# The routing weights of the top-2 layers, read in two halves of four experts

### What is the reference?

```python
logits = xt @ gate_w.T
scores = jax.nn.softmax(logits.astype(jnp.float32), axis=-1)
top_vals, idx = jax.lax.top_k(scores, K)                 # K = 2 of E = 8
weights = jnp.take_along_axis(scores, idx, axis=1)
xs = xt[:, None, :] * weights[:, :, None]
for e in range(E):
    mask = (idx == e).astype(x.dtype)
    h = jax.nn.silu(jnp.einsum('tkd,hd->tkh', xs, w1[e]) + b1[e])
    x2 = jnp.einsum('tkh,dh->tkd', h, w2[e]) + b2[e]
    x3 = jnp.einsum('tkd,hd->tkh', xs, w3[e]) + b3[e]
    y = y + jnp.sum(x2 * x3 * mask[:, :, None], axis=1)
z = jax.nn.silu(xt @ sw1.T) * (xt @ sw2.T) @ sw3.T
return (y + z).reshape(B, S, D)
```

### What was edited?

Each read is issued as two, experts 0 to 3 and then experts 4 to 7, 1024 KB each. Each half of each slot has a semaphore of its own, and `scale` waits at expert 0 and at expert 4.

```diff
-            stored, gB_in = st.semaphore("stored", 16), [st.semaphore(f"gB{s}_in", 16) for s in range(2)]
+            stored, gB_in = st.semaphore("stored", 16), [[st.semaphore(f"gB{s}_in{q}", 16) for q in range(2)] for s in range(2)]
...
                         t = 4 * n
-                        src = route[t // TL, :, t % TL * P:t % TL * P + N2]
-                        sync.dma_start(gB[n % 2][:], src.unsqueeze(0).broadcast_to([P, NE, N2])).then_inc(gB_in[n % 2].sem, 16)
+                        for q in range(2):
+                            e = slice(NE // 2 * q, NE // 2 * q + NE // 2)
+                            src = route[t // TL, e, t % TL * P:t % TL * P + N2]
+                            sync.dma_start(gB[n % 2][:, e, :], src.unsqueeze(0).broadcast_to([P, NE // 2, N2])).then_inc(gB_in[n % 2][q].sem, 16)
...
                     def scale(i, s, e):
                         n = 2 * i + s
-                        if e == 0:
-                            vec.wait_ge(gB_in[s].sem, gB_in[s].now(i))
+                        if e % (NE // 2) == 0:
+                            sig = gB_in[s][2 * e // NE]
+                            vec.wait_ge(sig.sem, sig.now(i))
                         ago(vec, h_ps, n, e - 1 if e >= 4 else e - 3)
```

### What did one profiled run look like?

One profiled execution on the slowest core, in us unless ns is written; L12 is line 12 of the kernel. 1 busy time (PEld: TensorE's weight loads), 2 busy tenths in 40 slices (PEclk: granted clock), 3 DMA queues, 4 the chain that ended last, 5 costly groups with the idle time before them and its releaser, 6 DMA issues. The chain is left out here.

```text
span 5568.9 us, 150206 instructions
## 1 busy us (share of the span) xinstructions
PE 4883.0 (88%) x60328; PEld 3315.6 (60%) x60328; DVE 3366.0 (60%) x6450; ACT 2020.4 (36%) x3674; POOL 530.4 (10%) x482
## 2 busy tenths in 40 slices
PE   5999959989959999999999979997888888857997
PEld 2555544446644457888888857784444444436786
DVE  4655558878858875555555554444666666664444
ACT  2444424446624444444444422222222222222222
POOL 2444400002200000000000000000111111110000
PEclk9999969999969999999999969998999999977999
DMA  2000014320025430000000000000000000000001
GB/s 78 0 0 0 0 43 80 75 46 1 0 38 81 79 76 0 0 0 0 0 0 0 0 0 0 0 0 19 20 20 20 20 20 20 20 10 0 0 0 30
DMA packets 72591, 111.26 MB, mean 20 GB/s; under 512 B 7280, under 2 KB 36176, under 8 KB 71888
## 3 DMA queue, kind: packets, MB, share of 16 engines
q1 hardware_dynamic: 71552, 105.63, 9.0%
q10 hardware_dynamic: 720, 0.67, 0.0%
HBM read 82.07 MB, written 4.72 MB: 16 GB/s over the span
## 5 line engine op out<-in xcount | busy, mean ns | idle before, releaser
L1484 DVE SCALAR_TENSOR_TENSOR large_f<-large_qk_ps,large_e 128x512 f32<-128x512 f32 x257 | 177.8, 692 | 437.6 <-ACT large_e L1444 437.6
L1331 PE MATMUL large_o_ps<-large_v,large_A 128*128 128x65 f32 x3072 | 395.6, 278 | 4.1
L1331 PEld LDWEIGHTS large_o_ps<-large_v,large_A 128*128 128x128 f32 x3072 | 362.1, 191 | 38.3 <-issue 10.8
L499 ACT ACTIVATE latent_probs<-latent_ring 128x1024 f32<-128x1024 f32 x192 | 186.1, 1021 | 222.0 <-PE latent_ring L386 222.0
L1495 DVE TENSOR_TENSOR large_A<-large_scores,large_mask 128x768 f32<-128x768 f32 x256 | 242.9, 949 | 7.3 <-PE large_scores L1331 7.3
L584 DVE TENSOR_REDUCE latent_part<-latent_ring 128x8 f32<-128x1024 f32 x132 | 154.9, 1215 | 148.3 <-PE latent_ring L362 148.3
L1331 PE MATMUL large_scores<-large_f 64*128 64x256 f32 (+1 forms) x2048 | 238.2, 349 | 0.0
L1331 PEld LDWEIGHTS large_scores<-large_f 64*128 64x128 f32 x2048 | 181.3, 186 | 86.1 <-issue 74.3
L1442 ACT ACTIVATE large_neg<-large_qk_ps 128x512 f32<-128x512 f32 x257 | 153.4, 597 | 217.1 <-PE large_qk_ps L1331 217.1
L1953 PE MATMUL delta_wide_bank<-delta_xT,delta_wtap 128*128 128x512 f32 x408 | 212.1, 653 | 19.4 <-DVE delta_outs L2343 16.5
L1453 ACT COPY large_yT<-large_yT_ps 128x256 f32<-128x256 f32 x256 | 95.3, 372 | 357.0 <-PE large_yT_ps L1392 357.0
(11 more groups left out here) (475 smaller groups left out, 11489.6 us busy)
## 6 DMA issues: line engine op xcount, KB each, us to landing
ffn_b_gB<-ffn_b_route SPq DMA_DIRECT2D x16, 2048.0 KB, 15.6
ffn_d_gB<-ffn_d_route SPq DMA_DIRECT2D x16, 2048.0 KB, 15.8
delta_prod<-delta_v_f SPq DMA_DIRECT2D x272, 70.0 KB
weights_in_turn<-F_w_dram SPq DMA_DIRECT2D x2, 2048.0 KB, 10.2
out_dram<-x SPq DMA_DIRECT2D x1, 4096.0 KB, 15.9
consts<-const_dram ACTq DMA_DIRECT2D x1, 514.5 KB, 3.6
weights_in_turn<-B_w1T_dram SPq DMA_DIRECT2D x1, 512.0 KB, 3.6
weights_in_turn<-B_w3T_dram SPq DMA_DIRECT2D x1, 512.0 KB, 4.3
```

The lines of the kernel that those rows point to most:

```text
L499: act.activation(probs[u][:, 8 * p:8 * p + 8, :], pair(T_SLOT[u][p]), ACT.Exp, scale=SCALE).then_inc(expd.sem, 1)
L1331: return pe.matmul(out, lhsT, rhs, start=start, stop=stop, **k)
L1484: vec.scalar_tensor_tensor(f[:, p % 2, :], QK[:], 0.0, e[:, p % 2, :], ALU.max, ALU.add).then_inc(f_ready.sem, 1)
```

### How fast was the old version?

| | before |
|---|---|
| time, median of 3 runs (lowest to highest) | 5576.12 us (5575.97 to 5577.95) |
| the profiled execution: its own time, its span | 5570.62 us, 5568.9 us |
| busy: PE, DVE, ACT, POOL | 4883.0, 3366.0, 2020.4, 530.4 us |
| mean granted TensorE clock | 0.937 |
| broadcast reads, first top-2 layer (`ffn_b`) | 16 of 2048 KB, 15.6 us to landing |
| broadcast reads, second top-2 layer (`ffn_d`) | 16 of 2048 KB, 15.8 us to landing |

### What was predicted before the run?

TensorE was taken to bound the steady loop, with each layer's first read exposed. Two layers at 6.5 us each save 13 us, less some 0.5 us for semaphores and issues, giving 5563.5 us, range 5560 to 5571 us.

### Faster or slower?

The edit hardly moved the run time (-0.19%).

| | before | after |
|---|---|---|
| time, median of 20 runs each (lowest to highest) | 5576.82 us (5567.57 to 5584.08) | 5567.15 us (5556.53 to 5581.16) |
| ratio to before, 95% interval | | 0.9981 (0.9975 to 0.9987) |
| the profiled execution: its own time, its span | 5570.62 us, 5568.9 us | 5575.90 us, 5574.2 us |
| main stage of the first top-2 layer (ffn_b) | 450.9 us | 444.8 us |
| main stage of the second top-2 layer (ffn_d) | 450.7 us | 446.1 us |

The ratio times 5576.82 us is a gain of 10.6 us (7.2 to 13.9 us by the interval). The last two rows are worked out here: from the small memset that GpSimd does first, behind the barrier, to the start of the layer's last residual addition. Together the two stages took 10.7 us less in the traced execution, which agrees with the measured gain; one trace of each kernel can't show more than that.

A forecast was written before the change was run, and what follows sets the result against it.

The forecast's parts named there:

- Nothing else in the meantime: Start of each top-2 layer: nothing else runs between the first read's issue at 784.92 and VectorE's first scaling at 800.49.
- Only the first read counts, the loop doesn't: Steady loop: TensorE busy 387.87 of 388 us, two slots hide the 15.6 us landing, so split and extra wait don't matter.
- The queue serves the halves in order: Exposed first read: a queue serves reads mostly in order, since two issued back to back landed after 15.6 and 26.4 us.
- the rival in which the queue mixes the halves: Exposed reads: first half lands hardly before 15.6 us, smaller transfers cost some 0.5 us; about 5577 us, no separate chance given.
- The second half is there in time: Wait at expert 4: its scaling moves from 809.79 to 803.3, the second half lands by about 801, so it is met.
- the gain for each layer: Earlier VectorE start behind each layer's first read: 5.4 us by the two landings, 7.0 us at 150 GB/s, 6.5 likely.
- The clock: TensorE's start in each layer: clock already at 0.50 in 791 to 793 and stays, so no gain or loss.
- The deduction for semaphores and issues: Whole kernel: some 0.5 us lost for two more semaphores to clear and 32 more issues.
- within 0.2%: Outcome case for the whole kernel's time: within 0.2% of before, chance 0.34.

### Why was the prediction right, and where it was too high?

**The main cause.** The kernel became 10.6 us faster because the first routing read of each of the two top-2 layers was exposed, and VectorE can now start when half of it has landed: 9.8 us after the issue in both layers instead of 15.6 and 16.0 us. Three kernels show it. With only the first read of each layer split, the gain was there (ratio 0.9974, 0.9963 to 0.9984); with all others split and the first whole it was not (1.0004, 0.9996 to 1.0013); with all reads in halves but the start tied to both halves it was not either (1.0003, 0.9994 to 1.0011). A fourth goes further the same way: with the first read in quarters VectorE starts 6.2 us after the issue in both layers, and the kernel is 19.5 us faster (12.3 to 26.8 us).

**Nothing else in the meantime.** The prediction said that nothing else runs between the issue of the exposed read and the first scaling. That was not quite so: in the kernel before, TensorE still worked on products that need no routing weights, until 787.4 us in the first layer, and ScalarE until 788.1 us, with the issue at 784.92 us. VectorE stood idle all the while, and from then on all engines did, until 800.49 us. This work ends within 3.1 us of the issue, before even a quarter of a read has landed, so it changes nothing in the sum.

**Only the first read counts, the loop doesn't.** The prediction took TensorE as the bound in the loop and the other reads as hidden. This held: from the first partial sum to the last residual addition a layer took 422.3 to 422.5 us in all traces, with and without the split.

**The queue serves the halves in order.** The prediction read this from two reads issued one right behind the other in the kernel before, which landed after 15.6 and 26.4 us. It held: half a read lands after 9.8 us, and where the start was tied to both halves they were there after 15.4 us in the first layer. So the rival in which the queue mixes the halves, and the first lands hardly before 15.6 us, falls. The page "DMA: Bandwidth & Descriptors" of the Trainium skill, section "Two DMAs through the same engine are not ordered", says that descriptors within one queue of one DMA engine start in order, but that an earlier one need not have finished writing when a later one completes. No run here shows single descriptors; each half has its own semaphore, so the kernel doesn't build on their order.

**The second half is there in time.** Expert 4 was forecast to be scaled 9.3 us after expert 0, behind the landing of the second half. It was scaled 9.0 us after it in the first layer and 10.1 us after it in the second, without idle time in front.

**The term that was mis-sized** is the gain for each layer. The prediction put it between 5.4 us (from the distance of the two landings) and 7.0 us (half a read at the 150 GB/s of a window) and took 6.5 us; it was 5.8 us in the first layer and 6.2 us in the second, 12.0 us in place of 13 us. The distance of the two landings was the better ruler than the rate in a window. That distance was taken a little short besides: the second of the two reads was issued 0.4 us after the first (785.3 and 784.9), so the landings lay some 11.2 us apart, which is 5.6 us for half a read. The page "DMA: Bandwidth & Descriptors" of the Trainium skill, section "Anatomy of one DMA — SWDGE (gpsimd) path", has a fit for DMAs that GpSimd issues: 2.0 us and the bytes at 436 GB/s. Taken for half a read, which SyncE issues here, that would be an estimate of 4.4 us to landing. The traces show 9.8 us, and they decide.

**The clock.** The prediction said that TensorE would start as slowly as before, with no gain or loss. The first part held: the granted clock was 0.50 when TensorE started again, in both layers of all six traces. But how long it stays there differs from start to start. TensorE's instructions at the start of the second layer, before (start us, us; `x2` is a pair of products of 128x512 in one row):

```profile
1643.24 2.08 PE L840 MATMUL ffn_d_x_ps<-ffn_d_xs,weights_in_turn 128*128 128x512 f32 x2 [15.75 <-DVE ffn_d_hz L937]
...
1645.11 1.65 PE L842 MATMUL ffn_d_h_ps<-ffn_d_xs,weights_in_turn 128*128 128x512 f32 x2
...
1646.59 1.02 PE L840 MATMUL ffn_d_x_ps<-ffn_d_xs,weights_in_turn 128*128 128x512 f32 x2
```

and after:

```profile
1631.49 2.08 PE L842 MATMUL ffn_d_x_ps<-ffn_d_xs,weights_in_turn 128*128 128x512 f32 x2 [9.59 <-DVE ffn_d_hz L940]
1633.36 1.92 PE L844 MATMUL ffn_d_h_ps<-ffn_d_xs,weights_in_turn 128*128 128x512 f32 x2
1635.07 1.91 PE L842 MATMUL ffn_d_x_ps<-ffn_d_xs,weights_in_turn 128*128 128x512 f32 x2
1636.78 1.32 PE L844 MATMUL ffn_d_h_ps<-ffn_d_xs,weights_in_turn 128*128 128x512 f32 x2
1637.93 1.02 PE L849 MATMUL ffn_d_z_ps<-ffn_d_h,weights_in_turn 128*128 128x512 f32 x2
```

A pair takes 1.9 us at 1.2 GHz and 1.02 us at 2.4 GHz. Before, TensorE was at full speed 3.4 us after its start (1646.59 - 1643.24), in the kernel after it was so only 6.4 us after its start (1637.93 - 1631.49). So from the first scaling to the first partial sum it took 8.1 us before and 9.5 us after, and 1.4 of the 6.2 us were lost again in this one execution, where the prediction's sum had put nothing. An early start does not always bring this: with only the first read split, which starts the layer just as early, it was 8.1 us. Over all six traces the stretch was 8.1 to 8.9 us where VectorE started late and 8.1 to 9.6 us where it started early, so that the earlier start has some part in the late rise is neither shown nor ruled out. The page "TensorE: Matmul & The Clock Gate" of the Trainium skill, section "What you observe", says that the moment of the rise varies from run to run, by 500 ns either way. That it varies the traces bear out, but by more: 3.4 against 6.4 us after the start.

**The deduction for semaphores and issues**, 0.5 us, is a term that no run shows. Where fifteen of sixteen reads were split, the two stages were 0.1 us shorter in sum than before, and the ratio's interval is wider than half a microsecond, so it stays open.

The forecast was a gain of 12.6 us (5563.5 us); 10.6 us were measured (7.2 to 13.9 us). The time, 5567.15 us, lies in the range of 5560 to 5571 us. The gain of 0.19% falls just short of 0.2%: it is the case "within 0.2%", which was given 0.34, and not the likelier one, which was given 0.63. The earlier starts of the traces (12.0 us) less what the late rise took (1.4 us) come to 10.6 us as well; that this meets the measured gain to the tenth is chance, since the interval is 7 us wide and each stage was traced once.

### What carries over to other kernels?

A read that is hidden in the loop can still be exposed once, at the start of the stage, as the first routing read was here in each layer: look for a wait with a count of 1 and a long idle time, and ask what the first consumer really needs of it. Split that transfer alone, in the order in which its parts are used; splitting the fifteen reads in the loop did nothing that could be measured. Pieces could be smaller still: the first read in quarters took 18.0 us off the two stages, in halves 10.7 and 12.4 us. Size the gain by the distance of two landings of the same kind of transfer rather than by the rate in a window: here 5.4 and 7.0 us were forecast by these two, and 5.8 and 6.2 us measured.

### What was not expected of the hardware?

The share of busy DMA engines does not tell how much is moved. In the kernel before, the same first read ran at half the busy share in the first layer (0.53 at 150 GB/s from 796 to 799 us) and at nearly the whole in the second, as this row of its windows shows (the last two columns are DMA share and GB/s):

```profile
1632.00:1636.00 4.00, 0.00 (x0) 0.00 (x0) 0.00 (x0) 0.00 (x0) 0.00 (x0) 0.59 1.04 153
```

It landed after 15.6 and 16.0 us all the same. At the same distance from the issue, 6 to 14 us behind it, the share was 0.46 to 0.54 in the first layer and 1.01 to 1.09 in the second, at some 150 GB/s in both. A share above 1 also says that the number can't be taken literally. Why it differs stays open.

With twice as many reads the issues themselves take longer on SyncE: the median is 436 and 504 ns with 32 reads of 1 MB in a layer, up to 1786 ns, against 360 ns with 16 reads of 2 MB, up to 577 ns. It costs nothing that shows: with fifteen of sixteen reads split the two stages were 0.1 us shorter than before.
